# Spacing the gathers of a pairwise-interaction tower: each row of four waits for a count of finished product units

## The chip, the cores and the metric

The kernel runs on one core of one Trainium2 chip. The metric is the device time of one execution in microseconds. The kernel before the change took 493.98 us (median of 3 runs, 492.53 to 494.96).

## The reference, cut to what matters

A batch of 1024 samples has 32 categorical fields. Each field has a table of 64-element rows; one row per field and sample is fetched by index. Every pair of fields (496 of them) is combined through a 64x64 matrix of its own, and the 496 values and 16 dense features go through a small network.

```
e = stack([tbl_f[ids[:, f]] for f in range(32)], axis=1)      # (1024, 32, 64)
p, q = e[:, ROW], e[:, COL]                                   # 496 pairs
kp = einsum('bpj,ipj->bpi', p, kernel)                        # kernel (64, 496, 64)
z = sum(kp * q, axis=-1)                                      # (1024, 496)
h = relu(concat([z, dense_ctx], 1) @ W_top1 + b_top1)         # 512
h = relu(h @ W_top2 + b_top2)                                 # 256
y = h @ W_top3
```

Everything is float32.

## The kernel before, in words

**Stages.** The batch is worked in four stages of 256 samples (`STAGES`, `WIDTH`). The 32 fields form 16 groups of two fields. In a stage, each group is brought into SBUF with embedding elements on the partitions: 64 partitions for one field of the group, 64 for the other, 256 samples in the free dimension (`pair`).

**Gathers.** A "row" of gathers is one group of one stage. It is four indirect DMAs (two blocks of 128 samples, two fields), issued by GpSimd at L399; they fetch table rows by index into one of four raw buffers (`RAW_RING`). The constants `GATHER` and `EVENT_OF` list the rows in order and the event that uses each. Row r goes to raw buffer r mod 4, so it may start only when the row four places earlier has been turned by TensorE. That is the wait on `transposed` in the GpSimd block (L394, L395). There are 61 rows; three groups of stage 0 come from small tables by a one-hot matmul instead (L546), and take no gather.

**Transposes.** An event (`transpose_event`) is TensorE turning a row, 128 samples by 128 elements, twice (L556); ScalarE then copies the result from PSUM into `pair` (L417). The table `TRANSPOSE_AT` (L211) writes out by hand at which unit each event stands in TensorE's order.

**Units.** The work is cut into 248 units, 62 to a stage. For each unit TensorE runs `products` (L572, eight recorded matmuls, into one of three PSUM buffers, `KP_RING`) and raises `kp_done` by one; VectorE multiplies that PSUM buffer by the partner field (L509, or two instructions at L519 where the partners are mixed) and raises `prod_done` by one. TensorE may be three units ahead of VectorE.

**Reductions.** Four units form a batch (`BATCHES`). TensorE sums the batch's products over partitions with a matrix of ones and zeros (L589, 32 recorded matmuls a batch, `reductions`). A batch is summed when TensorE has issued the third unit of the next batch (`summed_behind`). A stage has 62 units, so its last batch has only two units, and its reductions only 16 matmuls. In the steady part the order on TensorE is therefore: the two transposes of an event, the products of four units, the reductions of one batch, and again. At the end of a stage the pattern shifts by two units: behind unit 61 stand the reductions of a whole batch, then the products of units 62, 63 and 64, the 16 reductions of the short batch, and the transposes of unit 65.

**Where the releases stand before.** In the steady part of a stage the events are four units apart (27, 31, 35, ... 59; then 61, 65, 69, ... 121; then 123, 127, ... 183; then 185, 189, ...). At each end of a stage two events are only two units apart: 59 and 61, 121 and 123, 183 and 185. Rows of gathers are released in the same steps. Between release and use of a row lie 14 to 16 units.

**Other queues.** SyncE's queue loads the pair matrices in stage 0 (L337), copies half groups across partitions 32 times (L345), and loads the weights. ScalarE's own instructions are the copies at L417, L428, L429 and L435. After the four stages TensorE runs the network (L610, L616, L623).

The change touches the constants at L115, adds a function behind L216, and adds a wait to the GpSimd block.

Of the kernel before, what the change touches and what calls it, by code (L numbers as in the profile page):

```python
# [27 lines left out]
RAW_RING = 4  # L28
# [72 lines left out]
def groups_of(tile):  # L101
    owner, (factor, m) = tile
    return [owner // 2, factor] if m is None else [owner // 2, 2 * m, 2 * m + 1]
# [9 lines left out]
WARM = 9  # L113

HOT_FIRST, HOT_LAST_AT = 3, 0  # L115

DENSE_AT = 24

# [7 lines left out]
def unit_slots(u):  # L126
    return range(UNIT[u][1], UNIT[u][1] + UNIT_SLOTS)
# [56 lines left out]
def gather_order():  # L184

    gathers, events = [], []
    for st, n in enumerate(STAGES):
        for k in range(0, GROUPS, n):
            first = len(gathers)
            if st or k not in LOOKUP:  # L190
                gathers += [(g, st) for g in range(k, k + n)]
            events.append((st, k, n, range(first, len(gathers))))
    return gathers, events


GATHER, EVENT = gather_order()
EVENT_OF = [e for e, (st, k, n, raws) in enumerate(EVENT) for r in raws]
# [8 lines left out]
def group_event(st, k):  # L206
    return next(e for e, (s, first, n, raws) in enumerate(EVENT) if s == st and first <= k < first + n)
# [3 lines left out]
TRANSPOSE_AT = [0, 0, 0, 1, 2, 4, 7, 10, 13, 16, 19, 23, 27, 31, 35, 39, 43, 47, 51, 55, 59, 61, 65, 69, 73, 77, 81,  # L211
                85, 89, 93, 97, 101, 105, 109, 113, 117, 121, 123, 127, 131, 135, 139, 143, 147, 151, 155, 159, 163,
                167, 171, 175, 179, 183, 185, 189, 193, 197, 201, 205, 209, 213, 217, 221, 225]
assert len(TRANSPOSE_AT) == len(EVENT)
assert all(TRANSPOSE_AT[group_event(UNIT[u][0], g)] <= u
           for u in range(UNITS) for s in unit_slots(u) for tile in SLOT[s] for g in groups_of(tile))  # L216


def events_at(u):
# [18 lines left out]
def pairwise_tower(nc, dense, ids, hot_ids, row_no, small, tables, kd, ident_in, sel_in, w1, b1, w2, b2, w3, out):  # L238
    from contextlib import ExitStack
    ctx = ExitStack()  # L240
    with ctx:
# [3 lines left out]
        def sem(name):  # L245
            return ctx.enter_context(nc.semaphore(name))
# [60 lines left out]
        kp_done = sem("kp_done")  # L307
# [79 lines left out]
        @block.gpsimd  # L387
        def _(pool):
            nc.gpsimd.memset(z_sb[:, 0, 0:WIDTH], 0.0).then_inc(zeros_ready, 1)  # L389
            pool.wait_ge(ids_in, 16)  # L390
            for r, (g, b) in enumerate(GATHER):
                if b and not GATHER[r - 1][1]:
                    pool.wait_ge(ids_rest_in, 16)
                if r >= RAW_RING and EVENT_OF[r - RAW_RING] != (EVENT_OF[r - RAW_RING - 1] if r > RAW_RING else None):  # L394
                    pool.wait_ge(transposed, EVENT_OF[r - RAW_RING] + 1)  # L395
                for i in range(2):
                    for n in range(2):
                        f = 2 * g + n
                        nc.gpsimd.indirect_dma_start(  # L399
                            raw[:, r % RAW_RING, i, n, :], None, tables[f],  # L400
                            bass.IndirectOffsetOnAxis(ap=ids_sb[:, 2 * b + i, f:f + 1], axis=0),
                        ).then_inc(raw_in[r % RAW_RING], 16)
# [310 lines left out]
```

## Time and profile before

| what | value |
|---|---|
| median of 3 runs | 493.98 us |
| the profiled execution's own time | 495.97 us |
| its span, first to last instruction | 494.0 us |
| mean granted TensorE clock over the span | 0.955 |
| TensorE busy | 464.2 us (94%) |
| VectorE busy | 302.0 us (61%) |
| GpSimd busy | 232.1 us (47%) |
| ScalarE busy | 70.2 us (14%) |
| DMA, mean over the span | 48 GB/s |

"Busy" of TensorE counts modelled ends of pipelined matmuls, so a stretch in which matmuls trickle out one by one still looks nearly full. The timeline is of more use: a group of matmuls with its count and duration. "Idle before" behind an instruction is the time its engine stood still ahead of it, and the name behind the arrow is what the profile holds responsible; "remote" is a cause outside what was recorded, "issue" is none that it can see.

### The profile page before, as it was taken

What the parts mean: (1) busy time and instruction counts of PE and PEld (TensorE: products, weight loads), DVE (VectorE), ACT (ScalarE), POOL (GpSimd) and SP (SyncE); (2) the same over time, 40 slices, a digit from 0 to 9 for tenths busy, and PEclk for the clock granted to TensorE, in tenths of its full rate; (3) what the DMA queues carried; (4) which work ended last, traced back from release to release, by engine and by line L of the source; (5) the groups of instructions that cost most, each with busy time, mean ns of one, the idle gap of its engine ahead of it and who ended that gap; (6) DMA issues with size and microseconds to landing.
All of it is one profiled execution on the core that took longest, in us unless ns stands there. A gap on an engine that the chain in (4) does not pass through costs nothing.

```text
span 494.0 us, 10124 instructions
## 1 busy us (share of the span) xinstructions
PE 464.2 (94%) x4308; PEld 305.8 (62%) x4308; DVE 302.0 (61%) x300; ACT 70.2 (14%) x154; POOL 232.1 (47%) x249
## 2 busy tenths in 40 slices
PE   9666899999989999999979999999899999999997
PEld 6342466776655677777737767677467776774442
DVE  5333467777746877777637777777387777782000
ACT  1020111011111111101211110111121101101212
POOL 4754656566563666666645656666556600000000
PEclk9967979999997999999979999999889999999999
DMA  7232233433110111011111011111114100000000
GB/s 242 89 114 65 69 107 99 152 108 113 26 36 15 32 23 32 23 28 28 24 24 33 23 33 23 23 34 23 34 23 158 33 7 1 12 3 1 0 1 0
DMA packets 16513, 23.62 MB, mean 48 GB/s; under 512 B 5778, under 2 KB 9618, under 8 KB 16340
## 3 DMA queue, kind: packets, MB, share of 16 engines
q1 hardware_dynamic: 8080, 14.72, 9.4%
q0 software_dynamic: 7808, 8.01, 7.1%
q8 instruction: 35, 0.57, 0.5%
q10 hardware_dynamic: 580, 0.23, 0.2%
q14 instruction: 10, 0.08, 0.0%
HBM read 20.85 MB, written 0.00 MB: 42 GB/s over the span
## 4 chain that ended last, share of the span: by engine, by line
PE 92%; issue 3%; another core or an unknown queue 3%; DVE 1%; ACT 0%; POOL 0%; DVEq 0%; POOLq 0%
PE kp L572 52%; PE z_ps L589 24%; PE kp L610 6%; PE tr_ps L556 5%; PE kp L616 3%; PE kp L531 1%; PE tr_ps L546 1%; DVE prod L509 1%; PE kp L623 0%; ACT pair L417 0%; ACT prod L461 0%; POOL z_sb L389 0%; DVEq L508 0%; POOLq L702 0%
## 5 line engine op out<-in xcount | busy, mean ns | idle before, releaser
L509 DVE TENSOR_TENSOR prod<-kp,pair 128x1024 f32<-128x1024 f32 x224 | 261.2, 1219 | 138.8 <-PE kp L572 82.3
L399 POOL DMA_INDIRECT raw<-in_tbl,ids_sb x244 | 231.6, 949 | 163.2 <-PE tr_ps L556 99.9
L572 PE MATMUL kp<-pair,k_sb 64*128 64x256 f32 x1984 | 260.3, 396 | 11.6 <-issue 10.2
L572 PEld LDWEIGHTS kp<-pair,k_sb 64*128 64x128 f32 x1984 | 203.0, 191 | 54.5 <-issue 35.1
L589 PE MATMUL z_ps<-prod,ones_sel 128*32 128x256 f32 x1984 | 127.9, 391 | 5.6 <-issue 5.5
L589 PEld LDWEIGHTS z_ps<-prod,ones_sel 128*32 128x32 f32 x1984 | 59.5, 111 | 64.0 <-issue 23.4
L417 ACT ACTIVATE pair<-tr_ps 128x256 f32<-128x256 f32 x63 | 24.1, 382 | 283.3 <-PE tr_ps L556 262.6
L556 PE MATMUL tr_ps<-ident,raw 128*128 128x128 f32 x122 | 28.4, 317 | 8.7 <-ACT pair L417 8.3
L556 PEld LDWEIGHTS tr_ps<-ident,raw 128*128 128x128 f32 x122 | 12.9, 148 | 35.7 <-issue 27.0
L519 DVE TENSOR_TENSOR prod<-kp,pair 128x512 f32<-128x512 f32 x48 | 30.2, 683 | 0.8 <-PE kp L572 0.4
L610 PE MATMUL kp<-z_sb,k_sb 128*128 128x512 f32 x64 | 28.0, 595 | 0.0
L610 PEld LDWEIGHTS kp<-z_sb,k_sb 128*128 128x128 f32 x64 | 12.0, 190 | 15.2 <-issue 15.2
L429 ACT ACTIVATE pair<-pair 64x512 f32<-64x512 f32 x32 | 20.1, 629 | 0.8
L428 ACT ACTIVATE pair<-pair 64x256 f32<-64x256 f32 x32 | 13.1, 410 | 17.3 <-DVE prod L519 12.5
L489 DVE TENSOR_SCALAR prod<-hot_ids_sb,row_sb 128x512 f32<-128x512 int32 x24 | 10.7, 506 | 5.8 <-DMA row_sb<-in_row_no 5.5
L616 PE MATMUL kp<-prod,k_sb 128*128 128x512 f32 x32 | 13.9, 592 | 0.0
L435 ACT ACTIVATE z_sb<-z_ps 128x256 f32<-128x256 f32 x12 | 4.6, 383 | 61.7 <-PE z_ps L589 61.7
L455 ACT ACTIVATE prod<-kp,b_sb 128x512 f32<-128x512 f32 x8 | 5.5, 687 | 38.2 <-PE kp L610 19.3
L616 PEld LDWEIGHTS kp<-prod,k_sb 128*128 128x128 f32 x32 | 6.1, 190 | 7.7 <-issue 7.7
L546 PE MATMUL tr_ps<-prod,k_sb 128*64 128x256 f32 x64 | 7.8, 382 | 0.0
L531 PE MATMUL kp<-z_sb 128*128 128x256 f32 x18 | 6.5, 538 | 1.1 <-POOL z_sb L389 1.1
L546 PEld LDWEIGHTS tr_ps<-prod,k_sb 128*64 128x64 f32 x64 | 4.6, 136 | 2.9 <-issue 1.0
(15 smaller groups left out, 20.7 us busy)
## 6 DMA issues: line engine op xcount, KB each, us to landing
k_sb<-in_kd SPq DMA_DIRECT2D x14, 512.0 KB, 4.8
raw<-in_tbl,ids_sb POOLq DMA_INDIRECT x244
pair<-pair SPq DMA_DIRECT2D x32, 64.0 KB
k_sb<-in_small SPq DMA_DIRECT2D x6, 256.0 KB
k_sb<-in_w SPq DMA_DIRECT2D x1, 1024.0 KB
hot_ids_sb<-in_hot_ids SPq DMA_DIRECT2D x3, 256.0 KB, 4.4
k_sb<-in_kd SPq DMA_DIRECT2D x3, 256.0 KB
z_sb<-in_dense SPq DMA_DIRECT2D x1, 512.0 KB
```

The source lines that it names most:

```text
L399: nc.gpsimd.indirect_dma_start(raw[:, r % RAW_RING, i, n, :], None, tables[f], bass.IndirectOffsetOnAxis(ap=ids_sb[:, 2 * b + i, f:f + 1], ...
L417: nc.scalar.activation(pair[:, group_place(st, k):group_place(st, k) + n, :], event_ps(e)[:, 0:n * WIDTH].rearrange("p (n w) -> p n w", n= ...
L428: nc.scalar.activation(pair[one, a, :], pair[one, k, :], ACT.Copy).then_inc(mixed_copied, 1)
L429: nc.scalar.activation(pair[both, a:b + 1:b - a, :], pair[both, k + 1:k + 2, :].broadcast_to([64, 2, WIDTH]), ACT.Copy).then_inc(mixed_cop ...
L509: nc.vector.tensor_tensor(prod[:, u % PROD_RING, :, :].rearrange("p q (i n) -> p (q i) n", i=UNIT_SLOTS), kp[u % KP_RING][:, :, :].rearran ...
L519: last = nc.vector.tensor_tensor(prod[:, u % PROD_RING, :, i * WIDTH:(i + 1) * WIDTH], kp[u % KP_RING][:, :, i * WIDTH:(i + 1) * WIDTH], p ...
L546: last = nc.tensor.matmul(event_ps(e)[64 * i:64 * i + 64, 0:WIDTH], table_sb[:, lookup, i, c, :], hot(lookup, c)[:, i * WIDTH:(i + 1) * WI ...
L556: last = nc.tensor.transpose(event_ps(e)[:, to:to + P], raw[:, r % RAW_RING, i, :, :].rearrange("p a n -> p (a n)"), ident[:, :])
L572: last = nc.tensor.matmul(kp[u % KP_RING][:, q, i * WIDTH:(i + 1) * WIDTH], k_sb[rows, x, :], pair[rows, group_place(st, owner // 2), :], ...
L589: last = nc.tensor.matmul(z_ps[32 * g:32 * g + 32, :], ones_sel[:, 30 - col:62 - col], prod[:, u % PROD_RING, q, i * WIDTH:(i + 1) * WIDTH ...
L610: last = nc.tensor.matmul(dst[:, 0, :], w1_sb[:, c, n * P:(n + 1) * P], z_sb[:, c, h * ROWS:(h + 1) * ROWS], start=(c == 0), stop=(c == FC ...
L616: last = nc.tensor.matmul(dst[:, 0, :], w2_sb[:, c, n * P:(n + 1) * P], h1_sb[:, h, c, :], start=(c == 0), stop=(c == N1 - 1))
```

## The change

A list `RELEASE` gives for each row the unit at which it may start. Up to the rows freed before unit 27 nothing is different. From there on a row is released no earlier than four units after the release of the row before it. Where that is later than the unit of the event that frees the buffer, GpSimd waits in addition until TensorE has finished as many units of products.

```diff
+EVEN, EVEN_FROM = 4, 27
...
+def release_units():
+    out = []
+    for r in range(len(GATHER)):
+        u = TRANSPOSE_AT[EVENT_OF[r - RAW_RING]] if r >= RAW_RING else 0
+        out.append(max(u, out[-1] + EVEN) if u >= EVEN_FROM else u)
+    return out
+
+
+RELEASE = release_units()
...
                 if r >= RAW_RING and EVENT_OF[r - RAW_RING] != (EVENT_OF[r - RAW_RING - 1] if r > RAW_RING else None):
                     pool.wait_ge(transposed, EVENT_OF[r - RAW_RING] + 1)
+                if r >= RAW_RING and RELEASE[r] > TRANSPOSE_AT[EVENT_OF[r - RAW_RING]]:
+                    pool.wait_ge(kp_done, RELEASE[r])
```

Worked out, the list gives this: rows 4 to 21 keep their release, row 21 at unit 59. Row 22 goes from unit 61 to 63, and rows 22 to 37 are released at 63, 67, ... 123 in place of 61, 65, ... 121. Rows 38 to 53 are released at 127, 131, ... 187, four units after the event that frees their buffer (row 53: freed at 183). Rows 54 to 60 are released at 191, 195, ... 215, six units after it. So 39 rows get the added wait, and between release and use there are 14, then 12, then 10 units left.

## Rows read from the trace of the kernel before

**Rows 1.** The page's part 4: the chain that ended last, shares by engine.

```profile
PE 92%; issue 3%; another core or an unknown queue 3%; DVE 1%; ACT 0%; POOL 0%; DVEq 0%; POOLq 0%
```

**Rows 2.** Groups by line: operation, count, busy us, mean ns, idle before and releasers.

```profile
L509 DVE TENSOR_TENSOR prod<-kp,pair 128x1024 f32<-128x1024 f32 x224 | 261.2, 1219 | 138.8 <-PE kp L572 82.3 <-remote 37.0 <-ACT pair L417 16.8
L399 POOL DMA_INDIRECT raw<-in_tbl,ids_sb x244 | 231.6, 949 | 163.2 <-PE tr_ps L556 99.9 <-issue 58.8 <-DMA ids_sb<-in_ids 4.5
```

**Rows 3.** Timeline of PE, an undisturbed step of stage 3: start, duration, operation, count.

```profile
366.13 3.72 PE L572 MATMUL kp<-pair,k_sb 64*128 64x256 f32 x32
369.79 1.93 PE L589 MATMUL z_ps<-prod,ones_sel 128*32 128x256 f32 x32
371.65 0.44 PE L556 MATMUL tr_ps<-ident,raw 128*128 128x128 f32 x2
372.02 3.72 PE L572 MATMUL kp<-pair,k_sb 64*128 64x256 f32 x32
```

**Rows 4.** Timeline of PE at the first end of a stage.

```profile
143.49 1.68 PE L572 MATMUL kp<-pair,k_sb 64*128 64x256 f32 x11
146.08 1.11 PE L572 MATMUL kp<-pair,k_sb 64*128 64x256 f32 x4 [0.91 <-issue]
...
151.51 1.93 PE L589 MATMUL z_ps<-prod,ones_sel 128*32 128x256 f32 x16
...
154.00 4.70 PE L572 MATMUL kp<-pair,k_sb 64*128 64x256 f32 x32
```

**Rows 5.** Timeline of all engines there: GpSimd's gathers, VectorE's first multiplication behind.

```profile
132.72 0.94 POOL L399 DMA_INDIRECT raw<-in_tbl,ids_sb  x1 [1.46 <-PE tr_ps L556]
...
138.90 0.94 POOL L399 DMA_INDIRECT raw<-in_tbl,ids_sb  x1 [1.50 <-PE tr_ps L556]
...
147.65 0.94 POOL L399 DMA_INDIRECT raw<-in_tbl,ids_sb  x1 [0.30 <-issue]
...
150.64 3.49 DVE L509 TENSOR_TENSOR prod<-kp,pair 128x1024 f32<-128x1024 f32 x3 [7.50 <-remote]
```

**Rows 6.** Timeline of PE at the second and third ends of a stage.

```profile
246.09 1.56 PE L572 MATMUL kp<-pair,k_sb 64*128 64x256 f32 x10
...
257.43 4.19 PE L572 MATMUL kp<-pair,k_sb 64*128 64x256 f32 x32
...
349.58 1.83 PE L572 MATMUL kp<-pair,k_sb 64*128 64x256 f32 x11
...
359.73 4.24 PE L572 MATMUL kp<-pair,k_sb 64*128 64x256 f32 x32
```

**Rows 7.** Busy time by stretch: PE, PEld, DVE, ACT, POOL (x instructions), then PEclk, DMA share, GB/s.

```profile
149.50:160.80 11.30, 11.16 (x90) 6.71 (x89) 8.02 (x9) 1.43 (x3) 3.77 (x4) 0.71 0.06 13
160.80:235.00 74.20, 72.78 (x796) 53.09 (x796) 56.41 (x52) 10.41 (x25) 45.28 (x48) 1.00 0.12 28
```

**Rows 8.** Timeline in stage 0, no end of a stage near: a run of eight gathers.

```profile
49.40 0.94 POOL L399 DMA_INDIRECT raw<-in_tbl,ids_sb  x1 [4.71 <-PE tr_ps L556]
...
58.13 0.94 POOL L399 DMA_INDIRECT raw<-in_tbl,ids_sb  x1 [0.30 <-issue]
...
61.08 2.36 DVE L509 TENSOR_TENSOR prod<-kp,pair 128x1024 f32<-128x1024 f32 x2 [4.73 <-remote]
```

**Rows 9.** Timeline in stage 0: transposes at units 16 and 19, and the gathers they release.

```profile
69.65 0.44 PE L556 MATMUL tr_ps<-ident,raw 128*128 128x128 f32 x2
74.67 0.44 PE L556 MATMUL tr_ps<-ident,raw 128*128 128x128 f32 x2
...
70.36 0.94 POOL L399 DMA_INDIRECT raw<-in_tbl,ids_sb  x1 [2.79 <-PE tr_ps L556]
...
76.39 0.94 POOL L399 DMA_INDIRECT raw<-in_tbl,ids_sb  x1 [1.34 <-PE tr_ps L556]
```

**Rows 10.** Timeline of GpSimd in stage 1: first gathers of two rows, twelve rows apart.

```profile
161.21 0.94 POOL L399 DMA_INDIRECT raw<-in_tbl,ids_sb  x1 [2.18 <-PE tr_ps L556]
...
235.87 0.94 POOL L399 DMA_INDIRECT raw<-in_tbl,ids_sb  x1 [1.44 <-PE tr_ps L556]
```

## The prediction

> **What bounds the kernel now.** I read the chain that ended last first: TensorE holds 92% of it [rows 1]. So whatever stretches TensorE's sequence of matmuls costs time one for one, and idle time of the others costs nothing by itself. GpSimd, which the change touches, is busy under half of the span; it matters only through what its gathers do to TensorE and VectorE, or through a row that comes too late for its transposes.
>
> Second, TensorE's timeline in a step that nothing disturbs [rows 3]: products of four units 3.66 us (366.13 to 369.79), 32 reductions 1.86 us, two transposes 0.37 us. A step is 5.89 us. This is the measure for every other place.
>
> Third, the first end of a stage [rows 4]. From 143.49 TensorE has to do three units, 16 reductions and two transposes, and starts the next four units at 154.00: 10.51 us. By the measure this is 0.75 x 3.66 + 0.5 x 1.86 + 0.37 = 4.05 us. The loss is 6.46 us. The matmuls trickle (11, then a pause, then 4), and the four units behind it take 4.70 in place of 3.72 us, 0.98 more. That last part is the clock: over 149.5 to 160.8 the granted clock is 0.71, and 1.00 in the 74 us behind it [rows 7]; it fell after TensorE had trickled.
>
> Fourth, what stood still with it. VectorE waited 7.50 us for something outside the record, until 150.64 [rows 5]; in all it lost 37.0 us that way [rows 2]. GpSimd had issued gathers without a pause from 138.90 to 148.59 (147.65 + 0.94), eight of them, because the events of units 59 and 61 released two rows almost at once. An ordinary row is four gathers, 4 x 1.25 = 5.0 us (0.949 and 0.30 pause each [rows 2, 5]), and then a pause of some 1.5 us [rows 5]. VectorE went on 2.05 us after the run of eight had ended. The question is whether run and stall are cause and effect or only neighbours at the end of a stage. [Rows 8] answer best: in stage 0, with no end of a stage near, eight gathers ran on from 49.40 to 59.07 (first and last of the run shown), and VectorE waited 4.73 us and went on at 61.08, 2.01 us after their end. In the timeline I find no stall of several us in any stretch where the runs are of four.
>
> **The change part by part.**
>
> *The double release goes.* The three double releases (59/61, 121/123, 183/185) become releases at least four units apart. If no two rows run together, each end of a stage loses its stall. First: 6.46 + 0.98 = 7.44 us. Second: 257.43 - 246.09 = 11.34, less 4.05, is 7.29; the next four units 4.19 less 3.72, 0.47; together 7.76. Third: 359.73 - 349.58 = 10.15, less 4.05, is 6.10, and 4.24 less 3.72, 0.52; together 6.62 [rows 6]. Sum: 7.44 + 7.76 + 6.62 = 21.8 us.
>
> *Are the rows really apart?* Four units are not four units everywhere. From the release at 63 (products of unit 62 done) to that at 67 TensorE does products of four units, only 16 reductions, and two transposes: 3.66 + 0.93 + 0.37 = 4.96 us. A row on GpSimd is 5.0 us. So row 23 is released about when row 22 has been issued, and it is not plain that a pause remains. The same short interval comes at 127 to 131 and 187 to 191. The trace has two neighbours. Events two units apart do run together (0.30 us between gathers, no wait [rows 5]). Events at units 16 and 19 are 5.02 us apart (69.65, 74.67), and there the gathers did not join: the first row began at 70.36, should have been issued by 75.36, and the second began at 76.39, after 1.34 us of pause [rows 9]. By 70.36 - 69.65 = 0.71 us from transposes to gather it could have begun at 75.38, so the wake came 1.01 us late: near the end of a run of four, GpSimd's wait is answered late, and this is what keeps the rows apart. 4.96 is 0.06 from the case that stayed apart and far from the case that joined, so I take "apart", with doubt: at 127 the wait before was in the steady state, where an earlier answer was itself late, and the short interval can then end inside the run.
>
> *The added wait itself.* It is one more wait on 39 rows, on GpSimd's queue; behind it stand that row's four gathers and nothing else but later rows. Four gathers a row remain, no DMA is added. Queue by queue: SyncE's and ScalarE's order is untouched. Cost 0, covered by the pause of 1.34 to 1.5 us a row; without that cover it would be on the order of a wait, under 0.1 us.
>
> *Rows come later.* A row is released 2, 4 or 6 units later, with 14, 12 or 10 units left. Ten units are 2.5 steps, 14.7 us. A row needs 5.0 us of issuing and 2 us to land (the time VectorE went on behind the last gather bounds it). Nothing is late: 7.7 us are left. If a stall of 6 us hit in between, 1.7 us would still be left. Cost 0.
>
> *Another place in TensorE's step.* The release is no longer tied to the transposes. In stages 1 and 3 it stands two units behind them, in stage 2 behind the fourth unit. Over twelve rows the step with gathers is (235.87 - 161.21) / 12 = 6.22 us [rows 10] against 5.89 undisturbed, 0.33 us more. So late answers already cost TensorE something. They now fall where VectorE is at work on its four multiplications (1.219 us each [rows 2]), not where it is idle. Bounds: at best the step falls to the shortest that GpSimd showed between rows, 76.39 - 70.36 = 6.03, a gain of 0.19 x 39 = 7.4 us; at worst all of the lateness, 1.01 us a row, comes on top, 39 us. TensorE may be three units ahead, which hides most of it, so I take a quarter of today's 0.33 more, 0.08 x 39 = 3.1 us. The three ends of a stage become ordinary steps with an ordinary 0.33 us each: 1.0 us.
>
> *Sum.* Profiled execution 495.97 - 21.8 + 3.1 + 1.0 = 478.3 us. It stood 2.0 us over the median, so **476.3 us** in terms of the median.
>
> **The rivals.**
>
> *A. All three stalls go*: 476.3 us, chance 0.45.
>
> *B. One or two short intervals still join two rows.* Eight gathers then run on, only later, and that end keeps its 7.3 us (21.8 / 3): 483.6 or 490.9 us. For it: 4.96 against 5.0. Against: [rows 9]. The second end is the likeliest to keep it, since it comes after a whole stage in the new rhythm. Chance 0.21.
>
> *C. Nothing is gained*: 494 us, because all three intervals join, or because the stall belongs to the end of the stage. What speaks for the second is that the cross-partition copies and the short batch stand there too. Against it stand [rows 8]. Chance 0.20.
> The Trainium skill, page "SBUF — State Buffer", section "Who interferes with whom", knows one contention only, the port pair shared by VectorE and GpSimd, and says that "DMA never contends with a compute engine" and that TensorE and ScalarE never wait on anyone. By that rule the gathers could not hold TensorE, and the change would give nothing, case C. The trickle of TensorE and its timing [rows 4, 5, 8] speak against applying it here.
>
> *D. Slower.* The place is the middle of VectorE's four multiplications. A late answer there delays the first of them, TensorE runs into its limit of three units at the fourth, and every step grows. If it costs a third of the lateness, 0.3 us a row, it is 39 x 0.3 = 12 us; together with stalls that stay (joined rows) 506 us. It decides from 21.8 / 39 = 0.56 us a row on if the stalls go, and from any cost on if they stay. For it: VectorE's work, four times 1.219, fills 4.9 of 5.89 us. Chance 0.14.
>
> **How the numbers follow.** No change means within 0.5%, 491.5 to 496.5 us, about what a measurement of this kernel can tell. Faster: A and B, 0.66. Same: C, 0.20. Slower: D, 0.14. Range: below A lies half way to its lower bound, 476.3 - 7.4, with the profiled sum's slack of a few us, 469; above, all of B and C with 0.1 us a row, 494 + 4 = 498. D lies outside, and little else.
>
> **What would show it.** In the profile of the changed kernel: no wait of VectorE on "remote" over 2 us behind 130 us (before: 7.50 us at the first end, and the like at the two others); 16 reductions directly behind three quick units at each end of a stage; a pause of over 1 us between every two rows of gathers from row 22 on; granted clock near 1.00 in the slices that had 0.71; GpSimd's total wait now under products (L572). Case B shows eight gathers with 0.30 us pauses about 6 us later than before, and a stall that ends 2 us behind them. Case C without joined rows would show rows apart and the stall still there; that would refute the cause. D shows steps well over 6.22 us. The forecast is wrong if the stalls go and the time does not fall by more than 10 us, or if they stay.

## The result and the profile after

The changed kernel is slower: 508.3 us (median of 10 runs, 506.31 to 513.17) against 493.4 us for the kernel before (10 runs, 489.55 to 495.15); the ratio is 1.032, interval 1.028 to 1.036. The profiled execution took 510.89 us with a span of 508.2, so its span is to be set against the 494.0 of before.

A step, as before, is the products of four units, the reductions of a batch and the two transposes. In the changed kernel the lines have moved: the gather is L415, VectorE's multiplication L525 and L535, the products L588, the reductions L605, the transposes L572, ScalarE's copy L433.

First, the part that went as planned: the first end of a stage in the timeline of TensorE, which answers to [rows 4].

```profile
141.58 1.93 PE L605 MATMUL z_ps<-prod,ones_sel 128*32 128x256 f32 x32
143.44 3.25 PE L588 MATMUL kp<-pair,k_sb 64*128 64x256 f32 x24
146.62 1.07 PE L605 MATMUL z_ps<-prod,ones_sel 128*32 128x256 f32 x16
147.62 0.44 PE L572 MATMUL tr_ps<-ident,raw 128*128 128x128 f32 x2
147.99 2.86 PE L588 MATMUL kp<-pair,k_sb 64*128 64x256 f32 x24
```

Three units, 16 reductions and two transposes now take 147.99 - 143.44 = 4.55 us in place of 10.51. The other ends take 4.6 and 4.2 us. The clock did not fall either; busy time by stretch, with columns as in [rows 7]:

```profile
140.00:160.00 20.00, 17.37 (x179) 11.60 (x180) 13.32 (x16) 4.29 (x9) 11.37 (x13) 1.00 0.15 35
```

VectorE's waits on "remote" fell from 37.0 us to 13.1. But its waits for the products rose from 82.3 to 121.5. VectorE's waits in the changed kernel: us in all, number of times, and the longest:

```profile
DVE prod L525 <- PE kp L588: 121.5, 77, 3.9
...
DVE prod L525 <- remote: 13.1, 8, 5.7
```

The chain that ended last, by engine, answers to [rows 1]: TensorE 79% in place of 92.

```profile
PE 79%; another core or an unknown queue 12%; DVE 3%; issue 3%; ACT 2%; POOL 0%; DVEq 0%; ACTq 0%; POOLq 0%
```

**The account.** I took from both traces when TensorE began certain units. Between those points (us):

| units | before | after |
|---|---|---|
| up to 62 | 125.1 | 125.2 |
| 62-65, 124-127, 186-189 (the ends of stages) | 10.5 + 11.3 + 10.2 | 4.55 + 4.55 + 4.16 |
| 65-124 (stage 1) | 92.1 (6.24 per four units) | 104.8 (7.10) |
| 127-186 (stage 2) | 92.2 (6.25) | 105.3 (7.14) |
| 189-213 (stage 3, with gathers) | 37.1 (6.18) | 42.7 (7.12) |
| 213-247 (before: no gathers left; after: two steps still have them) | 47.1 | 48.6 |

The ends give 32.0 - 13.3 = 18.7 us back. The rest costs 12.7 + 13.1 + 5.6 + 1.5 + 0.1 = 33.0. Together + 14.3, the difference of the spans (14.2). Two things make up the 33.

**An ordinary step is longer.** An answer is called late here when an engine's instruction starts well behind the event that it waits for. The timeline of all engines in the middle of stage 1, one step; the weight loads are left out:

```profile
169.52 0.95 POOL L415 DMA_INDIRECT raw<-in_tbl,ids_sb  x1 [0.31 <-issue]
169.59 2.86 PE L588 MATMUL kp<-pair,k_sb 64*128 64x256 f32 x24
171.48 0.39 ACT L433 ACTIVATE pair<-tr_ps 128x256 f32<-128x256 f32 x1 [6.24 <-remote]
171.64 4.62 DVE L525 TENSOR_TENSOR prod<-kp,pair 128x1024 f32<-128x1024 f32 x4 [2.01 <-PE kp L588]
...
172.40 0.94 POOL L415 DMA_INDIRECT raw<-in_tbl,ids_sb  x1 [1.94 <-PE kp L588]
172.92 1.13 PE L588 MATMUL kp<-pair,k_sb 64*128 64x256 f32 x8 [0.47 <-DVE prod L525]
...
173.98 1.93 PE L605 MATMUL z_ps<-prod,ones_sel 128*32 128x256 f32 x32
...
176.21 2.86 PE L588 MATMUL kp<-pair,k_sb 64*128 64x256 f32 x24
```

The step is 176.21 - 169.59 = 6.62 us. How to read it: at 169.52 the fourth gather of a row starts. The products of the first unit are finished within a microsecond. Where nothing disturbs, VectorE starts 1.25 us behind the start of the four units (run e7_direct_on_gpsimd, below: 171.12 to 172.37). Here that would be 170.84. It starts at 171.64, 0.80 us late and 2.12 us behind the start of the fourth gather. ScalarE was answered at 171.48, 1.96 us behind it. The fourth unit needs the PSUM buffer of the first, so TensorE waits for VectorE: the "<-DVE prod" at 172.92. The changed kernel shows 19 such waits of TensorE behind 118 us, together 15.5 us; the kernel before shows two, of 0.26 and 0.51 us. Counting starts that are over some 0.2 us late, the whole trace has 53 late starts of VectorE behind unit 20, together 51.9 us; the one before has 9, 22.2 us, most of it in the three stalls.

**Almost all of the lateness arrives.** The 0.47 us is counted from the modelled end of a matmul and is not the whole price. From the start of the four units to the reductions TensorE takes 173.98 - 169.59 = 4.39 us, where [rows 3] has 3.66. That is 0.73 us more, for 0.80 us of lateness, and the step is 6.62 - 5.89 = 0.73 us longer. So only 0.07 us is hidden. Of the 28 steps from unit 65 on in which the first multiplication is over 0.5 us late, the ends of stages apart, 26 show the same: the four units are longer by the lateness less 0.05 to 0.07 us (0.71 us late gives 0.65 more, 1.32 gives 1.26, 2.37 gives 2.31). In the other two TensorE itself trickled.

**Rows still join, now in the middle of stages.** From the same view:

```profile
185.78 0.95 POOL L415 DMA_INDIRECT raw<-in_tbl,ids_sb  x1 [2.02 <-PE kp L588]
...
188.79 0.95 POOL L415 DMA_INDIRECT raw<-in_tbl,ids_sb  x1 [2.06 <-issue]
...
195.85 0.63 PE L605 MATMUL z_ps<-prod,ones_sel 128*32 128x256 f32 x4 [0.68 <-issue]
...
296.00 0.94 POOL L415 DMA_INDIRECT raw<-in_tbl,ids_sb  x1 [1.96 <-remote]
...
304.78 0.95 POOL L415 DMA_INDIRECT raw<-in_tbl,ids_sb  x1 [0.30 <-issue]
305.94 6.07 PE L588 MATMUL kp<-pair,k_sb 64*128 64x256 f32 x24 [0.73 <-issue]
307.73 2.36 DVE L525 TENSOR_TENSOR prod<-kp,pair 128x1024 f32<-128x1024 f32 x2 [5.70 <-remote]
```

At 185.78 a row issues its first gather and then pauses 2.06 us with no cause in the profile; when it has finished, the next row's wait has long been met, and seven gathers run on from 188.79. TensorE trickles. At 296.00 eight run on, because the count that releases the second row is reached at about 299.8, while the first row is still being issued. VectorE then stands still for 5.70 us, as in [rows 5]. The steps that hold these two places took 9.30 and 12.12 us.

The pause at 185.78 is no consequence of the new releases. It stands ahead of the 114th gather of the program in every trace that has as many, the kernel before included (behind 186.03, 0.54 us), and in e11, with half the gathers, it comes some 30 us later, at 217. A second one stands ahead of the 218th gather, 104 further on (here behind 370.99), in all traces that have as many but those of the kernel before and of e9, where that gather lies in a run of eight. So it goes by the count of gathers. It is 0.5 us long in some traces and up to 2.2 in others, the changed kernel's among them; why, the traces do not show.

How much each does: in the (59 + 59 + 24) / 4 = 35.5 steps of the three stages the median time from one row's first gather to the next is 6.18 us before and about 6.66 after. At 6.24, the mean of the segments before, and 6.66 a step that is 0.42 x 35.5 = 14.9 us. The other 16.5 us of those three segments are the places where rows joined, and other steps longer than 6.66 us. In stage 2 the steps take 5.9 to 7.0 us up to the join; behind it three take 6.8 and three 7.5 to 7.8.

### The profile page after: what moved, and what is told of

It is laid out like the page before. It is cut to its first block, busy times and chain, and to the rows that moved or that the text cites. A ratio compares the mean times of both kernels' runs of the same rounds, so it can differ in the third digit from the quotient of the medians.

```text
span 508.2 us, 10163 instructions
## 1 busy us (share of the span) xinstructions
PE 464.1 (91%) x4308; PEld 297.3 (59%) x4308; DVE 303.0 (60%) x300; ACT 70.8 (14%) x154; POOL 232.6 (46%) x249
## 4 chain that ended last, share of the span: by engine, by line
PE 79%; another core or an unknown queue 12%; DVE 3%; issue 3%; ACT 2%; POOL 0%; DVEq 0%; ACTq 0%; POOLq 0%
PE kp L588 43%; PE z_ps L605 21%; PE kp L626 5%; PE tr_ps L572 4%; DVE prod L525 3%; PE kp L632 3%; PE kp L547 1%; PE tr_ps L562 1%; ACT pair L433 1%; ACT pair L445 0%; PE kp L639 0%; ACT pair L444 0%; ACT prod L477 0%; ACT z_sb L451 0%
## 5 line engine op out<-in xcount | busy, mean ns | idle before, releaser
L525 DVE TENSOR_TENSOR prod<-kp,pair 128x1024 f32<-128x1024 f32 x224 | 262.3, 1219 | 150.9 <-PE kp L588 121.5
L415 POOL DMA_INDIRECT raw<-in_tbl,ids_sb x244 | 232.0, 951 | 183.9 <-PE kp L588 82.0
L588 PE MATMUL kp<-pair,k_sb 64*128 64x256 f32 x1984 | 262.4, 402 | 24.2 <-DVE prod L525 15.5
L588 PEld LDWEIGHTS kp<-pair,k_sb 64*128 64x128 f32 x1984 | 194.8, 194 | 77.8 <-issue 32.7
L605 PE MATMUL z_ps<-prod,ones_sel 128*32 128x256 f32 x1984 | 126.6, 383 | 5.2 <-issue 5.1
L605 PEld LDWEIGHTS z_ps<-prod,ones_sel 128*32 128x32 f32 x1984 | 59.6, 109 | 62.6 <-issue 27.5
L433 ACT ACTIVATE pair<-tr_ps 128x256 f32<-128x256 f32 x63 | 24.3, 385 | 290.0 <-PE tr_ps L572 165.1
L572 PE MATMUL tr_ps<-ident,raw 128*128 128x128 f32 x122 | 27.8, 310 | 10.7 <-ACT pair L433 10.0
L572 PEld LDWEIGHTS tr_ps<-ident,raw 128*128 128x128 f32 x122 | 12.7, 145 | 36.3 <-issue 25.6
L535 DVE TENSOR_TENSOR prod<-kp,pair 128x512 f32<-128x512 f32 x48 | 30.2, 683 | 1.7 <-PE kp L588 1.4
```

The lines of the kernel that those rows point to most:

```text
L415: nc.gpsimd.indirect_dma_start(raw[:, r % RAW_RING, i, n, :], None, tables[f], bass.IndirectOffsetOnAxis(ap=ids_sb[:, 2 * b + i, f:f + 1], ...
L433: nc.scalar.activation(pair[:, group_place(st, k):group_place(st, k) + n, :], event_ps(e)[:, 0:n * WIDTH].rearrange("p (n w) -> p n w", n= ...
L525: nc.vector.tensor_tensor(prod[:, u % PROD_RING, :, :].rearrange("p q (i n) -> p (q i) n", i=UNIT_SLOTS), kp[u % KP_RING][:, :, :].rearran ...
L535: last = nc.vector.tensor_tensor(prod[:, u % PROD_RING, :, i * WIDTH:(i + 1) * WIDTH], kp[u % KP_RING][:, :, i * WIDTH:(i + 1) * WIDTH], p ...
L572: last = nc.tensor.transpose(event_ps(e)[:, to:to + P], raw[:, r % RAW_RING, i, :, :].rearrange("p a n -> p (a n)"), ident[:, :])
L588: last = nc.tensor.matmul(kp[u % KP_RING][:, q, i * WIDTH:(i + 1) * WIDTH], k_sb[rows, x, :], pair[rows, group_place(st, owner // 2), :], ...
```

## The experiments

They ran on four chips, and on each of them the kernel before takes 505.0 to 505.8 us instead of 494. Its ordinary step there is about 6.4 us instead of 6.24, as far as e9, a control with a change of its own, tells; the kernel before itself has no trace from there. So ratios are compared, each against runs of the kernel before on the same chip. "Steps" are us per four units in stages 1, 2 and 3, "ends" the three pieces of three units, all read from one profiled execution as in the table above. The changed kernel itself, run again on one of these chips (**e12_changed_again**), took 504.2, 516.5, 519.7 and 526.7 us, which is 0.998 to 1.043 of the kernel before and too far apart for a ratio. That it is slower is shown by the ten runs of the result, and only in part here. Its ends were short (4.7, 5.0, 4.2) and its steps 7.08, 7.67 and 7.30.

> The changed kernel unaltered, on this chip, so that it stands beside the others under the same conditions: 1.02 to 1.04 of the kernel before, with four units at about 7.1 us over a stage, and no stall at the ends.

### Are the gathers the cause?

**e3_no_gathers_from_22**: the kernel before with `GATHER[:22]` in GpSimd's loop, so that the gathers of rows 22 on are left out, and TensorE's wait on `raw_in` cut to what was gathered.

> The kernel before, without the gathers of rows 22 to 60; the transposes of these rows read what is left in the raw buffers, so that part of the computation is left out. Theory: the stalls at all three ends of a stage come from the gathers, so they are gone (4.05 us from unit 62 to 65 and the like, in place of 10 to 11), and four units take 5.9 us in place of 6.2: about 459 us. Rival (the stall belongs to the end of a stage: cross-partition copies, short batch): stalls of 6 us stay at the ends, about 480 us.

Measured: 467.7 us (one run); steps 5.94, 5.94, 5.89; ends 4.9, 4.2, 4.2; no late start of VectorE. The stalls at the ends and the 0.3 to 0.5 us extra in every step are both the gathers' work.

**e7_direct_on_gpsimd** and **e8_direct_on_sync**: the changed kernel, with plain DMAs of as many bytes for rows 22 on, issued by GpSimd or by SyncE.

```diff
+                        if r >= 22:
+                            nc.gpsimd.dma_start(raw[:, r % RAW_RING, i, n, :],
+                                                tables[f][0:P, :]).then_inc(raw_in[r % RAW_RING], 16)
+                            continue
                         nc.gpsimd.indirect_dma_start(
```

> The changed kernel; from row 22 on GpSimd issues plain DMAs of the same size (rows 0 to 127 of the same tables) in place of the gathers, so the values of these rows are not those of the reference. If the late answers come from GpSimd issuing DMAs at all, four units stay at 7.0 us and the time near 1.03 of the kernel before; if they come from the reading of indices, they go, and four units take 5.9 us: 0.93 of it.

> As e7_direct_on_gpsimd, but the plain DMAs of rows 22 to 60 are issued by SyncE's queue, with the same releases and the same bytes; GpSimd has nothing to do behind row 21. If it is GpSimd's issuing that makes answers late, they go: four units at 5.9 us, about 0.93 of the kernel before. Rival (it is the DMA traffic itself): late answers stay, four units at 6.5 to 7.1 us.

Measured: 465.6 and 468.4 us (one run each); steps 5.94, 5.94, 5.89 in both. The timeline of e7 in stage 1:

```profile
171.12 3.72 PE L592 MATMUL kp<-pair,k_sb 64*128 64x256 f32 x32
...
172.37 2.36 DVE L529 TENSOR_TENSOR prod<-kp,pair 128x1024 f32<-128x1024 f32 x2 [1.27 <-PE kp L592]
173.69 2.12 POOL L416 DMA_DIRECT2D raw<-in_tbl  x4 [3.77 <-PE kp L592]
...
177.01 3.29 PE L592 MATMUL kp<-pair,k_sb 64*128 64x256 f32 x28
```

Same releases, same waits, same bytes, same queue: four plain DMAs take 2.12 us, and nobody is late. So neither the waits nor the amount of traffic is the cause, but the indirect DMAs. The plain ones differ in two ways at once, and these runs do not part them: they read 128 rows in order and not by index, and they keep GpSimd for 2.12 us and not for 5.0. The Trainium skill ("SBUF — State Buffer", "Who interferes with whom") says that DMA never contends with a compute engine. For the plain DMAs of this run the trace agrees, with steps of 5.89 to 5.94 us; for the indirect ones it does not, with 6.62.

**e11_two_gathers_a_row**: the changed kernel, `range(2 if r < 22 else 1)` for the sample blocks, so two gathers a row.

> The changed kernel with two gathers a row from row 22 on; the second block of 128 samples of these rows is left out. Between two rows GpSimd now pauses over 3 us. Theory (late answers need a run of three or four gathers; in e2_halves the pairs stood only some 0.5 us apart and counted as one run): no late answers, four units at 5.9 us, 0.93 of the kernel before. Rival (each gather makes answers late for itself): a late start in every step still, 6.2 us or more.

Measured: 470.3 us (one run); steps 5.94, 6.23, 5.89. In stages 1 and 3, where the release stands two units behind the transposes, nothing is late. In stage 2, where it stands behind the fourth unit, VectorE is late in every step but the first, by 0.30 to 0.38 us and twice by over 0.5, and a step costs 0.24 to 0.49 us. So the expectation held in two stages and its rival in the third. Two gathers are enough to make an answer late, about half as late as four do. Here it falls due 1.4 us behind the second; in stages 1 and 3, where it falls due 3.1 us behind, nothing is late:

```profile
295.53 0.94 POOL L415 DMA_INDIRECT raw<-in_tbl,ids_sb  x1 [0.30 <-issue]
295.66 4.03 PE L588 MATMUL kp<-pair,k_sb 64*128 64x256 f32 x32
...
297.27 4.62 DVE L525 TENSOR_TENSOR prod<-kp,pair 128x1024 f32<-128x1024 f32 x4 [1.57 <-PE kp L588]
```

VectorE was due at 295.66 + 1.25 = 296.91, and starts 0.36 us late, 1.74 us behind the second gather.

### Is it the place, or the added wait?

**e1_tied_two_ends**: the releases stay with the transposes, but the rows behind the first two ends wait for one event more, then two. This undoes the double releases at the first and second ends and leaves the place in the step.

```diff
+def released_by(r):
+    return r - RAW_RING + (r >= 22) + (r >= 37)
...
-                if r >= RAW_RING and EVENT_OF[r - RAW_RING] != (EVENT_OF[r - RAW_RING - 1] if r > RAW_RING else None):
-                    pool.wait_ge(transposed, EVENT_OF[r - RAW_RING] + 1)
+                if r >= RAW_RING and EVENT_OF[released_by(r)] != (EVENT_OF[released_by(r - 1)] if r > RAW_RING else None):
+                    pool.wait_ge(transposed, EVENT_OF[released_by(r)] + 1)
```

> Theory (late answers): near the end of a run of four gathers every engine that waits for a signal gets it late; this costs little where the releases stand at the transposes, because VectorE is idle there, and much where they stand in VectorE's multiplications. Here the releases stay at transposes, and only the first two ends of a stage are made even (rows from 22 on one event later, rows from 37 on two). Two of the three stalls go, 7.4 + 7.8 us, and the steps stay near 6.2 us: 493.4 - 15 = about 478 to 480 us. Rival (rows come too late when their release is moved back): rows 37 on have 8 units between release and use, less than in the changed kernel, so TensorE would wait at its transposes and the time would be above 494.

Measured: 492.9 us against 505.1; ratio 0.976, interval 0.973 to 0.979. Steps 6.39, 6.45, 6.63, ends 4.8, 4.9, 11.4. **Two stalls are gone and the steps are those of the kernel before** (6.35, 6.41, 6.69 in e9). This is faster than the kernel before, and than every execution of the changed one. The third end keeps its run of eight. The rival, that rows come too late with so few units left (6 to 12), is out.

**e5_tied_and_kp_wait**: e1 and, on rows 22 on, a second wait that is met by then.

```diff
+                if r >= 22:
+                    pool.wait_ge(kp_done, TRANSPOSE_AT[EVENT_OF[released_by(r)]])
```

> The kernel of e1_tied_two_ends with a second wait on each row from 22 on: on the count of finished product units that has just been reached when the transposes release the row, so it is always met already. The same 39 added waits on GpSimd as in the changed kernel, at the old place in the step. Theory (the place decides, not the wait): the same time as e1_tied_two_ends, 0.97 to 0.98 of the kernel before. Rival (the wait itself costs): 0.3 to 0.8 us more for each of 39 rows, so 1.00 of the kernel before or more.

Measured: 492.9 us against 505.8; ratio 0.975, interval 0.971 to 0.979; steps 6.48, 6.39, 6.44. A wait that is met costs nothing that these intervals show.

Of two waits the first stands on the gather instruction and the second is an instruction of its own; in the changed kernel the one that binds is the second. In its trace that instruction stands at 178.33 and the gather starts at 179.07, 0.74 us later. So I asked whether this form is the price.

**e13_one_wait**: the changed kernel without its wait on `transposed` where `kp_done` is waited for; the gather carries the only wait. **e15_waits_swapped**: both waits, the new one first. **e14_tied_separate_wait**: e5 with its waits swapped, so that the one that binds is the separate one.

```diff
+                even = r >= RAW_RING and RELEASE[r] > TRANSPOSE_AT[EVENT_OF[r - RAW_RING]]
+                if even:
+                    pool.wait_ge(kp_done, RELEASE[r])
+                elif r >= RAW_RING and EVENT_OF[r - RAW_RING] != (EVENT_OF[r - RAW_RING - 1] if r > RAW_RING else None):
+                    pool.wait_ge(transposed, EVENT_OF[r - RAW_RING] + 1)
```

> The changed kernel with the wait on the transposes left out where the wait on the unit count is made (that count is only reached behind those transposes), so that the first gather of the row carries the count's wait itself. Theory B (the separate wait instruction delays GpSimd by some 0.5 us a row, and GpSimd's row cycle paces TensorE): median row cycle 6.2 to 6.3 us in place of 6.67, the time 15 to 20 us under the changed kernel, 0.96 to 0.98 of the kernel before. Theory A (the place of the release in the step, through VectorE's first multiplication): row cycle 6.6 to 6.7, 1.02 to 1.03 of it.

> The kernel of e5_tied_and_kp_wait with its two waits in the other order: now the wait on the transposes, the binding one, is an instruction of its own, and the gather carries the count, which is always met. Releases stand at the transposes. Theory B: row cycle 6.7 us in place of 6.26, 39 x 0.45 = 17 us slower than e5, about 1.01 of the kernel before. Theory A: as e5, 0.97 to 0.98 of it.

> The changed kernel with its two waits in the other order and nothing else: the gather carries the wait on the count of units, and the wait on the transposes, long met, is the separate instruction. Theory B: as e13, 0.96 to 0.98 of the kernel before. Theory A: 1.02 to 1.03 of it.

| run | us | ratio (interval) | steps |
|---|---|---|---|
| e13 | 522.9 | 1.037 (1.028 to 1.045) | 6.67, 8.56, 6.79 |
| e15 | 527.6 | 1.047 (1.038 to 1.056) | 6.81, 8.44, 6.79 |
| e14 | 502.6 | 0.996 (0.992 to 1.000) | 6.70, 6.56, 6.80 |

Without the separate wait the changed kernel is no faster, so the form is not what makes it slow. But at the old place the form is worth 2% (e14 against e5, each by its ratio, on two chips); neither theory had e14 there, one said 1.01 and the other 0.97 to 0.98. Both follow from one thing, read from these traces. In stage 2 of e13:

```profile
276.35 2.86 PE L589 MATMUL kp<-pair,k_sb 64*128 64x256 f32 x24
276.96 0.95 POOL L416 DMA_INDIRECT raw<-in_tbl,ids_sb  x1 [0.30 <-issue]
278.21 0.95 POOL L416 DMA_INDIRECT raw<-in_tbl,ids_sb  x1 [0.30 <-issue]
...
280.31 4.62 DVE L526 TENSOR_TENSOR prod<-kp,pair 128x1024 f32<-128x1024 f32 x4 [3.93 <-PE kp L589]
281.59 1.13 PE L589 MATMUL kp<-pair,k_sb 64*128 64x256 f32 x8 [2.38 <-DVE prod L526]
282.66 1.93 PE L606 MATMUL z_ps<-prod,ones_sel 128*32 128x256 f32 x32
```

In e14, stage 2:

```profile
296.76 0.94 POOL L405 DMA_INDIRECT raw<-in_tbl,ids_sb  x1 [0.30 <-issue]
297.01 2.91 PE L578 MATMUL kp<-pair,k_sb 64*128 64x256 f32 x24
...
299.02 4.62 DVE L515 TENSOR_TENSOR prod<-kp,pair 128x1024 f32<-128x1024 f32 x4 [1.97 <-PE kp L578]
...
300.30 1.14 PE L578 MATMUL kp<-pair,k_sb 64*128 64x256 f32 x8 [0.38 <-DVE prod L515]
301.36 1.93 PE L595 MATMUL z_ps<-prod,ones_sel 128*32 128x256 f32 x32
```

And in e5, stage 1:

```profile
211.02 0.95 POOL L405 DMA_INDIRECT raw<-in_tbl,ids_sb  x1 [0.30 <-issue]
...
212.23 4.04 PE L578 MATMUL kp<-pair,k_sb 64*128 64x256 f32 x32
213.29 0.39 ACT L423 ACTIVATE pair<-tr_ps 128x256 f32<-128x256 f32 x1 [5.88 <-PE tr_ps L562]
...
213.79 2.36 DVE L515 TENSOR_TENSOR prod<-kp,pair 128x1024 f32<-128x1024 f32 x2 [1.58 <-PE kp L578]
```

VectorE is due 1.25 us behind the start of the four units. Set that against the start of the row's fourth gather, and the lateness against what the four units take over 3.66 us, up to the reductions:

| run | due, behind the 4th gather | started behind it | late | TensorE's four units, over 3.66 |
|---|---|---|---|---|
| e5 (and before, 208.51 / 209.73 in its trace) | 2.46 (2.47) | 2.77 (2.74) | 0.31 (0.27) | 0.31 (0.27) |
| e14 | 1.50 | 2.26 | 0.76 | 0.69 |
| after, 169.52 | 1.32 | 2.12 | 0.80 | 0.73 |
| e13 | -0.61 | 2.10 | 2.71 | 2.65 |

In the last three rows an answer that falls due between 0.61 us ahead of the start of the fourth gather and 1.5 us behind it comes only 2.1 to 2.3 us behind it, and the step pays the lateness less 0.06 or 0.07 us. The first row is another case: there TensorE's own matmuls of the first unit are 0.3 us slow, and VectorE starts as soon behind them as ever. At the old place the row ends early enough that the late answer falls on ScalarE's copy (213.29 is 2.27 behind 211.02) and on the time in which VectorE has nothing due; what even this place costs shows in four units that take 4.04 us (before, 4.00) in place of 3.72. In e14 GpSimd stands idle for 1.9 to 2.0 us between rows in place of 1.5, the fourth gather comes to stand 1.0 us nearer to VectorE's due time, and the first multiplication is late. In e13 the quicker wait puts the late answer over that multiplication entirely in stage 2.

This is not the whole rule. In stage 2 of the changed kernel, in the steps from units 159, 163 and 167, VectorE is due 0.13 us behind the third gather and starts 1.07 to 1.10 us behind it, ahead of the fourth. So answers are also given inside a run, and when is known only for the places that were measured.

### Other places in the step

**e6_even_plus_one** and **e4_even_plus_two**: the changed kernel with `return [u + (r >= 22) for r, u in enumerate(out)]`, or `u + 2 * (r >= 22)`.

> The changed kernel with each release from row 22 on one unit further: in stage 2 one unit behind the transposes, in stages 1 and 3 behind the third unit. Theory (the place in the step decides; two units behind cost 7.0 to 7.1 us for four units, at the transposes 6.2 to 6.4): in stage 2 the late answers end about one unit before VectorE's first multiplication, so 6.2 to 6.6 us; in stages 1 and 3 they fall on its second and third, 6.5 to 7.5 us. In all 0.99 to 1.04 of the kernel before. Rival (any release by the count of units costs the same): 7.0 to 7.1 us in all stages.

> The changed kernel with each release from row 22 on moved two units further, so that in stages 1 and 3 the releases stand at the transposes again, and in stage 2 two units behind them, as they stood in stages 1 and 3 of the changed kernel. The same 39 added waits. Theory (the place in the step decides): stages 1 and 3 fall from 7.1 to about 6.2 us for four units, stage 2 stays at 6.6 to 7.1: about 488 to 494 us. Rival (the added wait costs in itself, wherever it stands): about 508 us in all stages alike.

Measured: e6 516.4 us, ratio 1.022 (1.018 to 1.027), steps 7.20, 6.73, 7.67; its stage 2 is a little worse than the 6.2 to 6.6 expected. e4 531.9 us, ratio 1.049 (1.042 to 1.056), steps 7.86, 7.00, 8.84. I had expected e4 near e1, and was wrong about where it stands: two units later in stages 1 and 3 is the count behind the fourth unit, which is met ahead of the reductions, 2.3 us before the transposes are done. That is the place that stage 2 has in the changed kernel and in e13. Conversely stage 2 of e4, two units behind the transposes, takes 7.00, as stages 1 and 3 of the changed kernel do. Each of these places is slower than the transposes, where the steps are 6.4 to 6.6 us.

**e2_halves**: the changed kernel, with the second half of each row released two units later.

```diff
                 for i in range(2):
+                    if i and r >= 22:
+                        pool.wait_ge(kp_done, RELEASE[r] + 2)
                     for n in range(2):
```

> The changed kernel, with the second two gathers of each row from 22 on released two units behind the first two, so that gathers come in runs of two in place of four. Theory (late answers, which begin about 4.5 us after the start of a run): a run of two is over in 2.5 us and late answers should not appear; four units take near 5.9 us in place of 7.1, and the time is 455 to 465 us. Rival (what counts is how many gathers are issued in a given time, however they are grouped): nothing gets better, 500 to 515 us.

Measured: 504.8 us against 505.1; ratio 0.999 (0.997 to 1.002); steps 6.94, 6.73, 7.27, ends 4.7, 4.2, 4.2; 38 late starts. A miss: in stages 1 and 3 the second wait was met by the time GpSimd came to it, the halves stood 0.3 us apart, and four gathers remained one run. In stage 2 the halves of a row stand 1.5 us apart in most rows, but the next row follows the second half after 0.3 to 0.9 us. So no pair stands alone, and the run says nothing of pairs.

### Is VectorE's late start the whole path?

**e9_before_half_multiply** and **e10_after_half_multiply**: in stages 1 to 3 VectorE multiplies only half of each unit in the ordinary case, 690 ns in place of 1219, in the kernel before (control) and in the changed one.

```diff
+                if st and len({factor_place(st, tile) for tile in tiles}) == 1:
...
+                    nc.vector.tensor_tensor(
+                        prod[:, u % PROD_RING, 0:1, :].rearrange("p q (i n) -> p (q i) n", i=UNIT_SLOTS),
```

> The kernel before; VectorE's plain multiplications of stages 1 to 3 work on half of their elements, the other half of the products is left out (0.65 us each in place of 1.22). The control for e10. VectorE is not what holds TensorE here: the stalls at the ends and the steps of 6.2 to 6.4 us stay, 0.98 to 1.00 of the kernel before.

> The changed kernel with the same half multiplications. Theory (the late answer costs only through VectorE: its first multiplication of four starts 0.8 to 1.0 us late, and TensorE's fourth unit waits for its end): with a multiplication 0.57 us shorter that wait of about 0.5 us disappears, though the late starts stay; four units take 5.9 to 6.2 us, and the kernel is faster than e9_before_half_multiply by 10 us or more. Rival (TensorE itself is held): the steps stay at 6.6 to 7.1 us, and it is slower than e9 as the changed kernel was slower than the one before.

Measured: e9 506.6 us, ratio 1.004 (1.001 to 1.007), steps 6.35, 6.41, 6.69: VectorE's speed does not matter before. e10 took 503.5 us, ratio 0.999 (0.995 to 1.002), steps 7.12, 6.49, 7.24; only 3 us faster than e9 where I had expected 10 or more, but 15 us under the median of e12, which scatters, on the same chip. From its timeline in stage 1:

```profile
169.34 3.12 PE L597 MATMUL kp<-pair,k_sb 64*128 64x256 f32 x24
169.81 0.94 POOL L415 DMA_INDIRECT raw<-in_tbl,ids_sb  x1 [0.30 <-issue]
...
172.05 2.69 DVE L525 TENSOR_TENSOR prod<-kp,pair 128x512 f32<-128x512 f32 x4 [4.06 <-PE kp L597]
...
172.79 1.13 PE L597 MATMUL kp<-pair,k_sb 64*128 64x256 f32 x8 [0.33 <-DVE prod L525]
...
173.86 1.93 PE L614 MATMUL z_ps<-prod,ones_sel 128*32 128x256 f32 x32
```

The shorter multiplication was paid for with a later start: 172.05 is 169.34 + 1.25 + 1.46, and again 2.24 us behind the fourth gather. But the path is the one supposed. The four units take 173.86 - 169.34 = 4.52 us, 0.86 over 3.66, for 1.46 us of lateness. With the whole multiplication 0.06 or 0.07 us of lateness was hidden; now 0.60 us is, and the difference is the 0.53 us by which the multiplication is shorter (1219 to 690 ns). TensorE held by itself would not have gained that.

In stage 2 of e10 the first multiplication is not late at all and a step still takes 6.2 to 6.7 us: there the 32 reductions take 2.2 to 2.7 us in place of 1.86. So the first multiplication is the path in stages 1 and 3, and not the only one.

The step is a ring, as I read it. TensorE's second unit releases the row, the row ends 5 us later, VectorE is answered 2.2 us behind the start of its last gather, and TensorE cannot issue the fourth unit before VectorE has freed a buffer. Shorten the multiplication, and TensorE comes to the next four units sooner behind the row: VectorE falls due 0.78 us behind the fourth gather in place of 1.32, and is 1.46 us late in place of 0.80.

GpSimd is a member of the ring too, since its own wait is answered late. From the first gather of a row to the fourth are 3.75 us. In the changed kernel the separate wait of the next row is answered 2.14 us behind the fourth (171.66), and the gather follows 0.74 us later: 6.63 us, the step. In e14 this is 3.75 + 2.10 + 0.74 = 6.59 us, and the step from 297.01 takes 6.58. In e5, where the gather carries the wait, it is 3.75 + 2.45 = 6.20 us, and the step from 212.23 takes 6.20. So in settled steps GpSimd's row and TensorE's step have one length. Which of them sets it, no run shows: e13 took the separate wait out and did not come down to 6.2.

## Why the prediction was wrong, point by point

Forecast 476.3 us (469 to 498), measured 508.3; slower had 0.14.

- **The cause of the stalls: right.** Runs of eight gathers make them. Rival C's other reading, that the stall belongs to the end of the stage, is refuted by e3 and by the changed kernel's own ends of 4.2 to 4.6 us.
- **"The double release goes", 21.8 us: nearly right.** The ends gave 18.7 us between the marks used here, and the four units behind them no longer ran at a lower clock.
- **"Are the rows really apart?": right at the ends, wrong behind them.** No two rows joined at an end. But I looked for joins only there. Two pairs joined in the middle of stages: one behind the pause at the 114th gather, one because an undisturbed step of 5.89 us brought the release inside the row before.
- **"The added wait itself", cost 0: not refuted where it stood, wrong in its reason.** The pause between rows covers nothing, because the wait that binds ends that pause. A wait that is met costs nothing (e5). The one that binds stands in an instruction of its own, lengthens GpSimd's pause by some 0.4 us, where I had put under 0.1, and cost 2% at the old place (e14 against e5). In the changed kernel taking it out did not help (e13), since every start of the row near there brings VectorE's due time behind the third or fourth gather.
- **"Another place in TensorE's step", 3.1 us: this is the step that failed.** I wrote that late answers now "fall where VectorE is at work on its four multiplications", and then that "TensorE may be three units ahead, which hides most of it", and took a quarter of 0.33 us. The rows that would have given the size were there: [rows 9] showed an answer 1.01 us late, and the slack was to be worked out from [rows 3]. The runs show 0.80 us of lateness and 0.07 of slack, so that 0.73 us over 5.89 remain, and 0.42 over the 6.24 of before. Three units ahead hide next to nothing here, since the first of four multiplications is the one that the fourth unit waits for. Over 35.5 steps 0.42 us each is 14.9 us, and with the joins and the other long steps the term measured 31.4 us in place of 3.1, inside my own bounds (-7.4 to + 39) but near the other end of them. Those bounds did not enter the stated range: below A I took off the whole 7.4 us and wrote "half way", above B I allowed 0.1 us a row.
- **Rival D: its mechanism came true.** It named the place (the first of the four multiplications), the limit (TensorE at the fourth unit) and a price of 0.3 us; 0.42 was measured for it. It decides from 0.56 us a row, I wrote; ordinary steps alone stayed below that. It took the joined rows besides, which I had left to B as a matter of the ends, 33.0 us in all against 18.7. B and D were treated as separate cases, and what happened was D with joins away from the ends. That the measured 508.3 us lie near D's 506 is in part luck: D had 12 us for the steps and the rest for stalls that stay at the ends, which they did not.

What stays open: what makes the pause ahead of the 114th and 218th gather, and its length; which member of the ring sets the step; and why the changed kernel scatters so much more in e12. What indirect DMAs do to the answers of the other engines is known here only by its timing. Releases that stand apart and yet at the transposes at all three ends were not tried: a third shift leaves a row four units, 5.9 us, for 5.0 us of issuing and 2 us of landing.

## What to carry to other kernels

When a change moves the release of background work, ask not only whether it is spread evenly but which instruction of the critical engines falls due behind its end; here 0.4 us more of pause between rows was worth 2%, and the old place was good. A cost that another engine's slack "mostly hides" is to be worked out as lateness less slack, in us, before a share of it is taken: here 0.80 less 0.07. And undo a burst at its own trigger (e1: one event later, 2.4% faster) before giving the work a new trigger.

## What the runs showed of the hardware

- Four indirect DMAs in a run on GpSimd (0.95 us each, 1.25 us apart) hold back answers of VectorE, ScalarE and GpSimd: in the settled steps shown, until 2.0 to 2.5 us behind the start of the fourth. With eight, TensorE trickles and VectorE stands for 5 to 8 us. Two in a run make VectorE 0.30 to 0.55 us late where it falls due 1.4 us behind the second, and not where it falls due later (e11); plain DMAs of the same size do nothing of the kind (e7, e8).
- Four plain DMAs cost GpSimd 2.12 us against 5.0 for four indirect ones.
- The second wait written ahead of a gather becomes an instruction of its own; where it is the one that binds, the gather starts 0.74 us behind it.
- In these traces GpSimd pauses 0.5 to 2.2 us ahead of the 114th gather of a program and, 104 gathers on, ahead of the 218th, wherever in the program they stand.
- The granted clock was 0.50, the level of 1.2 GHz, from 149.5 to 156 us in the kernel before, behind the trickle of TensorE that begins at 145 us; in the changed kernel it was 1.00 over each end of a stage, and 0.74 from 303 to 316 us, behind its own join.
- The kernel before takes 493.4 us in the runs of the result and 505.0 to 505.8 on the four chips of the experiments. Steps without gathers are 5.89 to 5.94 us on those and 5.89, undisturbed, in the trace of before.
